# Attention groups in another order and with other lags on every engine, statistics eight groups ahead, and head 3 compared straight from PSUM on VectorE

## The chip, the cores and the metric

The kernel runs on one core of one Trainium2 chip. The metric is the device time of one execution in microseconds (us).

## What is computed

A residual block over x of 32 graphs, 256 nodes, 128 features: a layer norm, graph attention with four heads, an elu and a residual sum, then a second layer norm, a feed-forward layer with a gelu, and for each node the one of eight experts that the gate ranks first.

```python
Wh = jnp.einsum('bnf,hfd->bhnd', x, W)          # x is layer-normed
ei = jnp.einsum('bhnd,hd->bhn', Wh, a1)
ej = jnp.einsum('bhnd,hd->bhn', Wh, a2)
e = ei[:, :, :, None] + ej[:, :, None, :]
e = jnp.where(e > 0, e, ALPHA * e)
e = jnp.where(adj[None, None] > 0, e, MASK_VAL)
att = jax.nn.softmax(e, axis=-1)
h = jnp.einsum('bhij,bhjd->bhid', att, Wh)
...
x = x + elu(h)
x = x + ffn(layernorm(x))                       # top-1 of 8 experts
```

## The kernel before

The 8192 nodes are 64 tiles of 128, taken in 16 groups of four tiles (two graphs). The program has three stages: attention over the 16 groups, phase 2 (second layer norm, hidden layer, gate, and a scattered store of each row into its expert's list), and a last stage that reads the lists and computes the chosen expert. The change lies in attention and in its seam with phase 2.

Each engine runs its own list of bodies, written out by hand as pairs (lag, body) and unrolled by `run_stages`: in iteration t the engine runs every body in the list's order, each for group t - lag. Engines meet through semaphores alone, so the order in a list decides what queues behind a body that waits. At the seam `run_stages` interleaves: after attention's iteration 16 it alternates one ending iteration of attention with one beginning iteration of phase 2, until the largest lag of that engine's list is served.

For a group n the work passes through these bodies. VectorE's `stats_of` takes means and variances. GpSimd's `rstd_of` and `normalise` write `xn`. TensorE's `transposes` and ScalarE's `xT_out` make `xTs`; `project` (L616) writes `Wh` and the scores to PSUM. VectorE's `e_out` copies the scores to `eh` and takes `emax`, then `guard_rows` (TensorE), `guard_max` (VectorE), `guard_back` (TensorE) and `guard_args` (VectorE, ending in `held`, L806) give the guarded exponents. ScalarE's `exps` feeds VectorE's `V_out`, which writes `V` from PSUM; `V_high` (ScalarE, `Vhi`) and `V_low` (GpSimd, `Vlo`, L414) split it. Apart from that, for each head the matmul of `ei_heads` (L638) broadcasts the scores of 512 nodes over PSUM, ScalarE's `steep_heads` (L535, four activations per head) turns them into a steep relu, and `C_heads` on VectorE (L814) takes the minimum with the mask: `C` is 1 where the score sum is positive and the nodes are adjacent. `sum_tiles` (TensorE) multiplies `C` with `Vhi` and `Vlo`; `divide` and `invert` (VectorE), `h_out` (GpSimd, `hh`), `relu_h`, `exp_h`, `x_plus_relu` (GpSimd, `xr`) and `add_elu` finish. The elu's pieces and `h_out` make the tail of the chain. `project` of a group waits for `V_out` of the group before, since both use the PSUM tile of `Wh`.

In phase 2, GpSimd's `put` (L465) issues four indirect stores for a group, and `rstd_of2` (`p_veps`, L456, and the power, L458) the second norm's factors; VectorE's `normalise2` is L888, ScalarE's `high_part` writes `xT_hi`, `gelu` is L553, and `logits_out` L560. In the last stage VectorE's L1196 adds an expert's result, read from PSUM, to the row.

## Time and profile before

| | |
|---|---|
| time, median of 3 runs | 527.12 us (526.44 to 527.46) |
| the profiled execution's own time | 528.42 us |
| its span, first to last instruction | 526.7 us |
| attention | about 0 to 237 us of the span |
| phase 2, then the last stage | to about 350 us, then 371 to 526.7 us |
| busy: TensorE, VectorE, ScalarE, GpSimd | 369.3, 376.0, 305.2, 299.8 us |
| granted TensorE clock, mean | 0.934 of full speed |

A program's time is a little above its span, as there is some time ahead of the first and behind the last instruction. Busy time says how full an engine is, not whether it sets the end; for that the order of instructions in one iteration and the idle time ahead of each have to be read.

### The profile page before, as it was taken

How to read it: one execution, taken by the hardware profiler on the slowest of the kernel's cores; microseconds unless marked ns; L12 is line 12 of the kernel's file. 1: busy time of each engine (PE TensorE's matmuls, PEld its weight loads, DVE VectorE, ACT ScalarE, POOL GpSimd, SP SyncE). 2: the span in 40 equal slices, each digit the busy share in tenths (PEclk: the TensorE clock that was granted, in tenths of full speed). 3: DMA queues.
4: the chain of work that ended last, by engine and by line, in shares of the span. 5: the costliest groups of instructions: out<-in, count | busy, mean ns of one | idle time of the engine just before them, and what ended most of it. 6: DMA issues, size and time to landing. Idle time of an engine off the chain costs nothing. (4 is left out here: it accounts for less than half of the span.)

```text
span 526.7 us, 12035 instructions
## 1 busy us (share of the span) xinstructions
PE 369.3 (70%) x3469; PEld 240.8 (46%) x3470; DVE 376.0 (71%) x1201; ACT 305.2 (58%) x635; POOL 299.8 (57%) x365
## 2 busy tenths in 40 slices
PE   0686666666666666755978888750299999999980
PEld 0354444444444444442534444430156666667660
DVE  4277778888888888878777878864277878777840
ACT  1286786666666666624755566610086677777740
POOL 3346666666666666343378788675005555555552
PEclk9999999999999999966999999955589999999995
DMA  8300000000000000000011111112212222222210
GB/s 207 88 22 21 21 21 22 21 20 20 21 20 20 25 0 1 1 0 1 7 43 43 39 43 42 36 48 77 47 37 73 74 72 76 75 66 73 72 35 0
DMA packets 27718, 21.46 MB, mean 41 GB/s; under 512 B 5520, under 2 KB 24469, under 8 KB 27684
## 3 DMA queue, kind: packets, MB, share of 16 engines
q1 hardware_dynamic: 20336, 9.73, 7.4%
q0 software_dynamic: 4352, 8.53, 4.8%
q10 hardware_dynamic: 2996, 2.79, 2.1%
q8 instruction: 16, 0.26, 0.2%
q14 instruction: 18, 0.15, 0.1%
HBM read 11.91 MB, written 9.65 MB: 41 GB/s over the span
## 5 line engine op out<-in xcount | busy, mean ns | idle before, releaser
L535 ACT ACTIVATE steep<-psum,eh 128x256 bf16<-128x256 f32 x256 | 100.5, 486 | 64.2 <-PE psum L638 59.7
L1069 POOL DMA_INDIRECT out<-yo,idx_out x72 | 70.9, 984 | 83.9 <-DVE yo L1196 67.4
L465 POOL DMA_INDIRECT lists<-x_all,place x64 | 67.0, 1046 | 22.5 <-issue 22.2
L814 DVE TENSOR_TENSOR C<-steep,mask 128x1024 bf16<-128x1024 bf16 x64 | 61.8, 966 | 21.3 <-ACT steep L535 21.3
L638 PE MATMUL psum<-xTs,Wa1rep 128*128 128x512 f32 x128 | 64.5, 627 | 0.0
L1091 ACT ACTIVATE psum<-psum,b_sb 128x512 f32<-128x512 f32 x72 | 46.5, 662 | 30.2 <-PE psum L1124 30.0
L1146 PE MATMUL psum<-Wd_lo,H_hi 128*128 x288 | 59.4, 222 | 1.9 <-DVE H_lo L1183 1.8
L1148 PE MATMUL psum<-Wd_hi,H_lo 128*128 x288 | 58.6, 218 | 0.0
L1147 PE MATMUL psum<-Wd_hi,H_hi 128*128 x288 | 58.5, 218 | 0.0
L1183 DVE TENSOR_TENSOR H_lo<-psum,H_hi 128x512 f16<-128x512 f32 x72 | 47.8, 685 | 14.5 <-ACT H_hi L1098 14.4
L553 ACT ACTIVATE H<-psum,b_sb 128x512 f32<-128x512 f32 x64 | 42.4, 688 | 22.6 <-PE psum L691 22.5
L414 POOL TENSOR_TENSOR Vlo<-V,Vhi 128x1056 f16<-128x1056 f32 x16 | 35.0, 2185 | 33.3 <-ACT Vhi L516 33.3
L421 POOL TENSOR_TENSOR xr<-x_all,hr 128x512 f32<-128x512 f32 x16 | 21.0, 1310 | 41.2 <-issue 35.2
L1098 ACT ACTIVATE H_hi<-psum 128x512 f16<-128x512 f32 x72 | 41.0, 600 | 0.6
L658 PE MATMUL psum<-Vhi,C 128*128 128x66 f16 x512 | 41.0, 196 | 0.0
L658 PE MATMUL psum<-Vlo,C 128*128 128x66 f16 x512 | 40.9, 196 | 0.0
L616 PE MATMUL psum<-Wcat,xTs 128*128 128x140 f32 x128 | 21.1, 313 | 24.2 <-DVE V L826 23.5
L1172 DVE TENSOR_SCALAR xn<-xg 128x128 f32<-128x128 f32 x72 | 23.2, 372 | 19.1 <-DMA xg<-lists 18.7
L658 PEld LDWEIGHTS psum<-Vhi,C 128*128 128x128 bf16 x512 | 36.7, 99 | 0.0
L658 PEld LDWEIGHTS psum<-Vlo,C 128*128 128x128 bf16 x512 | 34.8, 99 | 0.0
L1124 PE MATMUL psum<-p_xT_lo,W_hi 128*128 128x512 f16 x72 | 28.5, 395 | 7.3 <-issue 3.2
L689 PE MATMUL psum<-xT_lo,W_hi 128*128 128x512 f16 x64 | 25.1, 391 | 10.8 <-DVE xT_lo L894 10.8
(157 smaller groups left out, 1002.5 us busy)
## 6 DMA issues: line engine op xcount, KB each, us to landing
xg<-lists SPq DMA_DIRECT2D x72, 66.0 KB, 1.9
x_all<-in_x SPq DMA_DIRECT2D x16, 256.0 KB, 2.9
out<-yo,idx_out POOLq DMA_INDIRECT x72, 2.3
lists<-x_all,place POOLq DMA_INDIRECT x64, 2.4
lists<-nobody SPq DMA_DIRECT2D x5, 66.0 KB, 2.8
lists<-nobody ACTq DMA_DIRECT2D x4, 66.0 KB
adj_i<-in_adj SPq DMA_DIRECT2D x1, 256.0 KB, 5.4
W_sb<-in_L_ffn_W ACTq DMA_DIRECT2D x1, 256.0 KB
```

Source lines behind the costliest of these rows:

```text
L465: pool.indirect_dma_start(out=lists[:, :], out_offset=bass.IndirectOffsetOnAxis(ap=place[G.p][:, q:q + 1], axis=0), in_=x_all[:, G.n * Q + ...
L535: last = act.activation(steep[h % 2][:, b, jt, :], ei_ps[h][:, b * N:(b + 1) * N], ACT.Relu, bias=eh[G.p][:, 2, JT * b + jt, h:h + 1], sca ...
L553: act.activation(H_sb[G.p][:, k, :], h_ps[k][:], ACT.Gelu, bias=b1_sb[:, k:k + 1], scale=1.0 / W_SCALE).then_inc(s2_gelu, 1)
L638: pe.matmul(ei_ps[h][:], Wa1rep[:, h, :], xTs[G.p][:], start=True, stop=True).then_inc(s_ei, 1)
L658: last = pe.matmul(dst[:, h, :, :].rearrange("p t d -> p (t d)"), C[G.p][:, h, b, jt, i_cols], v[:, JT * b + jt, h, :, :].rearrange("p t d ...
L814: dve.tensor_tensor(C[G.p][:, h].rearrange("p b t i -> p b (t i)"), steep[h % 2][:].rearrange("p b t i -> p b (t i)"), mask[:].rearrange(" ...
L1069: pool.indirect_dma_start(out=out[:, :], out_offset=bass.IndirectOffsetOnAxis(ap=idx_out[G.p][:, q:q + 1], axis=0), in_=yo[G.p][:, q, :], ...
L1091: act.activation(h_ps[k][:], h_ps[k][:], ACT.Gelu, bias=b1_sb[:, k:k + 1], scale=1.0 / W_SCALE).then_inc(s4_gelu, 1)
L1146: pe.matmul(y, H_hi[G.p][tile], W_low, start=(k == 0), stop=False)
L1147: pe.matmul(y, H_hi[G.p][tile], W_high, start=False, stop=False)
L1148: pe.matmul(y, H_lo[G.p][tile], W_high, start=False, stop=False)
L1183: dve.tensor_tensor(H_lo[G.p][:, k, :], h_ps[k][:], H_hi[G.p][:, k, :], ALU.subtract).then_inc(s4_Hlo, 1)
```

## The change

The lists of all four compute engines get another order and other lags; the largest lag goes from 5 to 6 on VectorE and from 4 to 5 on ScalarE and GpSimd. Each head gets its own semaphore (`s_ei[h]`, `s_steep[h]`, `s_C[h]`), so that heads can go in any order (1 of an older group, then 0, 3 and 2). Head 3 no longer passes through ScalarE: VectorE compares the PSUM scores with the negated score of the other node and multiplies with the mask, in four `scalar_tensor_tensor` of 256 columns. The statistics of groups 0 to 7 are taken ahead of the first iteration and then those of group t + 8 in iteration t; all x is loaded at the start from SyncE's queue, ahead of the weights `W1` and `Wd`, whose loads move there from ScalarE's queue. The factors of the layer norm are worked out in five batches instead of once a group. `Vlo` is made in two halves. `exps` writes straight into `V`, so that a copy falls away. VectorE's attention is unrolled in full; TensorE's and ScalarE's loop begins at iteration 8 instead of 6.

```diff
 SCALE_LN = 10 * 0.6931471805599453
-START1 = 6
+START1 = 8
+AHEAD = 8
+DIRECT = (3,)
...
+                load_x(0)
                 with nc.allow_non_contiguous_dma(reason="small weights, once"):
                     sp.dma_start(Wcat[:, 0:F].rearrange("p (h d) -> p h d", h=H),
                                  W.rearrange("h f d -> f h d")).then_inc(s_wa_in, 16)
-
-                def load_x(G):
...
-                run_stages(sp, Phase(GROUPS, 2, 4, [(0, load_x)]))
+                sp.dma_start(adj_i[:], adj.rearrange("(t p) j -> p t j", p=P)).then_inc(s_adj, 16)
+                for n in range(1, GROUPS):
+                    load_x(n)
+                sp.dma_start(W1_sb[:], W1[:, :]).then_inc(s_w, 16)
+                for half in range(2):
+                    sp.dma_start(Wd_sb[:, half * 16:(half + 1) * 16, :],
+                                 Wd[half * 4:(half + 1) * 4].rearrange("e (k p) c -> p (e k) c", p=P)
+                                 ).then_inc(s_w, 16)
...
-                    pool.wait_ge(s_lnshift, G.n + 1)
+                    for batch, (first, _) in enumerate(BATCHES):
+                        if G.n == (first if first < AHEAD else first - 3):
+                            rstd_of(batch)
+                    pool.wait_ge(s_lnshift, 1 + sum(first <= G.n for first, _ in BATCHES[1:]))
                     if from_group(G, 2):
                         wait_apart(pool, s_xT, G.n - 1, s_passed)
...
+                def V_low(b):
+
+                    def body(G):
+                        pool.wait_ge(s_V, 2 * (G.n + 1))
+                        pool.wait_ge(s_Vhi, G.n + 1)
+                        if b == 0 and from_group(G, 2):
+                            wait_apart(pool, s_agg, Q * (G.n - 1), s_passed)
+                        two, flat = slice(JT * b, JT * (b + 1)), "p q h t d -> p (q h t d)"
+                        pool.tensor_tensor(Vlo[G.p][:, two].rearrange(flat), V[G.p][:, two].rearrange(flat),
+                                           Vhi[G.p][:, two].rearrange(flat), ALU.subtract).then_inc(s_Vlo, 1)
+                    return body
 
...
                            Phase(GROUPS, 2, GROUPS, [
-                    (4, x_plus_relu), (2, V_low), (0, rstd_of), (0, normalise), (3, h_out)]),
+                    (1, normalise), (5, h_out), (3, V_low(1)), (5, x_plus_relu), (2, V_low(0))]),
...
                     if from_group(G, 2):
                         act.wait_ge(s_num, Q // 2 * (G.n - 1))
-                    act.activation(ex[G.p][:, 0], shifted[G.p][:, 0], ACT.Exp, bias=scale_ln[:])
-                    act.activation(ex[G.p][:, 1], shifted[G.p][:, 0], ACT.Exp, bias=scale_ln[:], scale=0.2)
-                    act.activation(ex[G.p][:, 2], held[G.p][:], ACT.Exp, scale=-0.8).then_inc(s_ex, 1)
+                    act.activation(V[G.p][:, :, :, 0, D], shifted[G.p][:, 0], ACT.Exp, bias=scale_ln[:])
+                    act.activation(V[G.p][:, :, :, 1, D], shifted[G.p][:, 0], ACT.Exp, bias=scale_ln[:], scale=0.2)
...
                            Phase(GROUPS, 2, START1, [
-                    (2, steep_heads((0,))), (2, exps), (1, xT_out), (2, steep_heads((1,))), (2, V_high),
-                    (2, steep_heads((2, 3))), (4, exp_h), (1, split_weights)]),
+                    (2, steep_head(0)), (3, steep_head(1)), (2, exps), (5, exp_h), (2, steep_head(2)), (1, xT_out),
+                    (2, V_high), (1, split_weights)]),
...
                            Phase(GROUPS, 2, START1, [
-                    (1, transposes), (3, sum_tiles((0, 1))), (1, project), (2, ei_heads((2, 3))),
-                    (1, guard_rows), (3, sum_tiles((2, 3))), (1, guard_back), (1, ei_heads((0, 1)))]),
+                    (1, transposes), (3, sum_tiles((0, 1))), (2, ei_head(1)), (1, project), (1, ei_head(0)),
+                    (3, sum_tiles((2, 3))), (1, guard_rows), (1, ei_head(3)), (1, guard_back), (1, ei_head(2))]),
...
+                for n in range(1, AHEAD):
+                    stats_of(Group(n, n // 2, n % 2))
...
-                            dve.wait_ge(s_steep, H * G.n + h + 1)
+                        if h in DIRECT:
+                            dve.wait_ge(s_ei[h], G.n + 1)
+                            dve.wait_ge(s_eh, G.n + 1)
+                            for b in range(GB):
+                                for jt in range(JT):
+                                    last = dve.scalar_tensor_tensor(
+                                        C[G.p][:, h, b, jt, :], ei_ps[h][:, b * N:(b + 1) * N],
+                                        eh[G.p][:, 2, JT * b + jt, h:h + 1], mask[:, jt, :], ALU.is_gt, ALU.mult)
+                            last.then_inc(s_C[h], 1)
+                        else:
+                            dve.wait_ge(s_steep[h], G.n + 1)
                             dve.tensor_tensor(C[G.p][:, h].rearrange("p b t i -> p b (t i)"),
                                               steep[h % 2][:].rearrange("p b t i -> p b (t i)"),
                                               mask[:].rearrange("p t i -> p (t i)").unsqueeze(1).broadcast_to([P, GB, JT * N]),
-                                              ALU.min).then_inc(s_C, 1)
+                                              ALU.min).then_inc(s_C[h], 1)
                     return body
...
                     Wh = Wh_ps[:, :, 0:F].rearrange("p q (h d) -> p q h d", h=H)
                     for t in range(2):
                         dve.tensor_tensor(V[G.p][:, :, :, t, 0:D], Wh,
-                                          ex[G.p][:, t].unsqueeze(3).broadcast_to([P, Q, H, D]), ALU.mult)
-                    dve.tensor_copy(V[G.p][:, :, :, :, D], ex[G.p][:, 0:2].rearrange("p t q h -> p q h t")
-                                    ).then_inc(s_V, 1)
+                                          V[G.p][:, :, :, t, D].unsqueeze(3).broadcast_to([P, Q, H, D]), ALU.mult
+                                          ).then_inc(s_V, 1)
 
...
-                           Phase(GROUPS, 2, START1, [
-                    (2, C_heads((0,))), (4, relu_h), (2, V_out), (3, divide(0)), (0, stats_of), (2, C_heads((1,))),
-                    (1, e_out), (5, add_elu), (3, divide(1)), (3, invert), (1, guard_max), (2, C_heads((2,))),
-                    (1, guard_args), (2, C_heads((3,)))]),
+                           Phase(GROUPS, 2, GROUPS, [
+                    (-AHEAD, stats_of), (3, C_head(1)), (5, relu_h), (2, V_out), (6, add_elu), (2, C_head(2)),
+                    (3, divide(0)), (1, e_out), (4, invert), (2, C_head(3)), (1, guard_max), (3, divide(1)),
+                    (1, guard_args), (1, C_head(0))]),
```

On VectorE a middle iteration reads like this before, from head 3's `C` of one group and, as the next iteration begins, head 0's of the next (together the first row) to the elu's end (the last):

```order
L814 TENSOR_TENSOR C<-steep,mask 128x1024 x2
L850 TENSOR_SCALAR hr<-hh 128x512
L824 TENSOR_TENSOR V<-psum,ex 128x16x32 x2
L826 COPY V<-ex 128x32
L836 TENSOR_TENSOR rB<-psum,ex 128x264
L840 TENSOR_TENSOR num<-psum,rB 128x264
L776 BN_STATS stats<-x_all 128x6 x4
L780 BN_AGGR mv<-stats 128x2 x4
L814 TENSOR_TENSOR C<-steep,mask 128x1024
L785 COPY eh<-psum 128x48
L789 TENSOR_TENSOR emax<-eh 128x8
L856 SCALAR_TENSOR_TENSOR x_all<-eh_exp,xr 128x4x128
```

The same engine in a middle iteration with no statistics left, as it is now, from head 0's `C` and, as the next iteration begins, head 1's (together the first row) to the guard's maximum:

```order
L860 TENSOR_TENSOR C<-steep,mask 128x1024 x2
L895 TENSOR_SCALAR hr<-hh 128x512
L870 TENSOR_TENSOR V<-psum,V 128x16x32 x2
L901 SCALAR_TENSOR_TENSOR x_all<-eh_exp,xr 128x4x128
L860 TENSOR_TENSOR C<-steep,mask 128x1024
L881 TENSOR_TENSOR rB<-psum,ex_held 128x264
L885 TENSOR_TENSOR num<-psum,rB 128x264
L822 COPY eh<-psum 128x48
L826 TENSOR_TENSOR emax<-eh 128x8
L891 RECIPROCAL rden<-num 128x16
L854 SCALAR_TENSOR_TENSOR C<-psum,eh,mask 128x256 x4
L831 TENSOR_REDUCE gmax<-psum 8x1
```

The first two `C` stand side by side now, `V` comes third, the elu and head 2 stand between `V` and the scores' copy, and head 3 is the row of four comparisons from PSUM; statistics stand in iterations 0 to 7 only.

On ScalarE the seam with phase 2 (`xT_hi` and `H` belong to phase 2, `eh_exp` to attention's elu) reads before:

```order
L522 ACTIVATE eh_exp<-hh 128x512 x2
L546 ACTIVATE xT_hi<-psum 128x512
L522 ACTIVATE eh_exp<-hh 128x512
L553 ACT_TABLE_LOAD
L553 ACTIVATE H<-psum,b_sb 128x512 x4
L546 ACTIVATE xT_hi<-psum 128x512
L553 ACTIVATE H<-psum,b_sb 128x512 x4
L546 ACTIVATE xT_hi<-psum 128x512
```

and now:

```order
L534 ACTIVATE eh_exp<-hh 128x512
L562 ACTIVATE xT_hi<-psum 128x512
L534 ACTIVATE eh_exp<-hh 128x512
L569 ACT_TABLE_LOAD
L569 ACTIVATE H<-psum,b_sb 128x512 x4
L562 ACTIVATE xT_hi<-psum 128x512
L534 ACT_TABLE_LOAD
L534 ACTIVATE eh_exp<-hh 128x512
L569 ACT_TABLE_LOAD
L569 ACTIVATE H<-psum,b_sb 128x512 x4
```

One exponential of attention stands behind phase 2's first gelu now, with a table load on either side of it.

On GpSimd the seam (`p_veps` is phase 2's, `Vlo`, `hh` and `xr` are attention's) reads before:

```order
L414 TENSOR_TENSOR Vlo<-V,Vhi 128x1056
L429 TENSOR_TENSOR hh<-num,rden 128x512
L456 TENSOR_SCALAR p_veps<-x_all 128x4
L458 TENSOR_TENSOR x_all<-p_veps,mhalf 128x4
L421 TENSOR_TENSOR xr<-x_all,hr 128x512
L429 TENSOR_TENSOR hh<-num,rden 128x512
```

and now:

```order
L429 TENSOR_TENSOR Vlo<-V,Vhi 128x528
L472 TENSOR_SCALAR p_veps<-x_all 128x4
L474 TENSOR_TENSOR x_all<-p_veps,mhalf 128x4
L445 TENSOR_TENSOR hh<-num,rden 128x512
L429 TENSOR_TENSOR Vlo<-V,Vhi 128x528
L437 TENSOR_TENSOR xr<-x_all,hr 128x512
L472 TENSOR_SCALAR p_veps<-x_all 128x4
L474 TENSOR_TENSOR x_all<-p_veps,mhalf 128x4
L445 TENSOR_TENSOR hh<-num,rden 128x512
L437 TENSOR_TENSOR xr<-x_all,hr 128x512
```

The last half of `Vlo` and `hh` and `xr` of three groups stand behind phase 2's first factors now, where it was one `hh` and two `xr` before; the factors wait for phase 2's first statistics on VectorE.

## Rows read from the trace of the kernel before

**Rows 1.** Busy time by window: PE, PEld, DVE, ACT, POOL, then clock.

```profile
35.90:220.00 184.10, 123.77 (x1464) 87.78 (x1462) 147.50 (x381) 125.62 (x312) 116.04 (x145) 1.00 0.06 17
```

**Rows 2.** Page, part 5: busy and mean ns, then idle ahead and releaser.

```profile
L535 ACT ACTIVATE steep<-psum,eh 128x256 bf16<-128x256 f32 x256 | 100.5, 486 | 64.2 <-PE psum L638 59.7
...
L465 POOL DMA_INDIRECT lists<-x_all,place x64 | 67.0, 1046 | 22.5 <-issue 22.2
L814 DVE TENSOR_TENSOR C<-steep,mask 128x1024 bf16<-128x1024 bf16 x64 | 61.8, 966 | 21.3 <-ACT steep L535 21.3
```

**Rows 3.** VectorE in order of time, one iteration: start, us, instruction, idle.

```profile
128.30 0.69 DVE L814 TENSOR_TENSOR C<-steep,mask 128x1024 bf16<-128x1024 bf16 x1 [1.16 <-ACT steep L535]
...
129.24 1.28 DVE L824 TENSOR_TENSOR V<-psum,ex 128x512 f32<-128x512 f32 x2
130.44 0.38 DVE L826 COPY V<-ex 128x32 f32<-128x32 f32 x1
...
131.53 0.86 DVE L776 BATCH_NORM_STATS2 stats<-x_all 128x6 f32 x4
...
132.85 2.05 DVE L814 TENSOR_TENSOR C<-steep,mask 128x1024 bf16<-128x1024 bf16 x1
134.82 0.20 DVE L785 COPY eh<-psum 128x48 f32<-128x48 f32 x1
...
135.27 0.69 DVE L856 SCALAR_TENSOR_TENSOR x_all<-eh_exp,xr 128x512 f32 x1
137.03 0.43 DVE L836 TENSOR_TENSOR rB<-psum,ex 128x264 f32<-128x264 f32 x1 [1.07 <-PE psum L658]
```

**Rows 4.** The line of held on VectorE: duration ns min/median/max.

```profile
L806 DVE TENSOR_SCALAR held<-shifted x16: 174/826/828, 21.1 to 217.6; 128x16 f32<-128x16 f32 x16
```

**Rows 5.** GpSimd in order of time, the same iteration.

```profile
125.03 1.48 POOL L429 TENSOR_TENSOR hh<-num,rden 128x512 f32<-128x512 f32 x1
129.49 1.28 POOL L421 TENSOR_TENSOR xr<-x_all,hr 128x512 f32<-128x512 f32 x1 [2.98 <-issue]
132.17 2.18 POOL L414 TENSOR_TENSOR Vlo<-V,Vhi 128x1056 f16<-128x1056 f32 x1 [1.40 <-ACT Vhi L516]
...
136.66 1.75 POOL L405 TENSOR_SCALAR xn<-x_all,rstd,shift 128x128 f32<-128x128 f32 x4 [0.24 <-POOL shift L398]
```

**Rows 6.** TensorE in order of time, the same iteration.

```profile
130.97 1.19 PE L616 MATMUL psum<-Wcat,xTs 128*128 128x140 f32 x8 [1.72 <-DVE V L826]
132.00 1.88 PE L638 MATMUL psum<-xTs,Wa1rep 128*128 128x512 f32 x4
135.27 0.27 PE L623 MATMUL psum<-ident,emax 128*8 128x128 f32 x1 [1.40 <-DVE emax L789]
```

**Rows 7.** ScalarE in order of time, first steep of the iteration.

```profile
126.69 1.57 ACT L535 ACTIVATE steep<-psum,eh 128x256 bf16<-128x256 f32 x4 [2.95 <-PE psum L638]
```

**Rows 8.** VectorE at the start: first statistics, head 0's C of group 1.

```profile
9.69 0.86 DVE L776 BATCH_NORM_STATS2 stats<-x_all 128x6 f32<-128x128 f32 x4
...
35.92 0.69 DVE L814 TENSOR_TENSOR C<-steep,mask 128x1024 bf16<-128x1024 bf16 x1 [1.71 <-ACT steep L535]
```

**Rows 9.** Page, part 2: rate of all DMA in 40 equal slices of the span.

```profile
GB/s 207 88 22 21 21 21 22 21 20 20 21 20 20 25 0 1 1 0 1 7 43 43 39 43 42 36 48 77 47 37 73 74 72 76 75 66 73 72 35 0
```

**Rows 10.** VectorE at the end: last iteration, first normalising of phase 2.

```profile
220.05 0.69 DVE L814 TENSOR_TENSOR C<-steep,mask 128x1024 bf16<-128x1024 bf16 x1 [1.07 <-ACT steep L535]
...
221.00 1.28 DVE L824 TENSOR_TENSOR V<-psum,ex 128x512 f32<-128x512 f32 x2
...
237.55 1.80 DVE L888 TENSOR_SCALAR p_xn<-x_all 128x128 f32<-128x128 f32 x4
```

**Rows 11.** ScalarE at the seam: table load, first logits.

```profile
241.75 1.28 ACT L553 ACT_TABLE_LOAD   x1
...
252.62 0.69 ACT L560 ACTIVATE lgT<-psum,bg_sb 128x512 f32<-128x512 f32 x1 [0.29 <-PE psum L702]
```

**Rows 12.** VectorE L1196, a scalar_tensor_tensor from PSUM: duration ns min/median/max.

```profile
L1196 DVE SCALAR_TENSOR_TENSOR yo<-psum,xg x72: 337/343/353, 389.8 to 513.1; 128x128 f32<-128x128 f32 x72
```

More of the change, by code:

```diff
@@ L212, in build @@
         s_adj = sem("adj_loaded")
-        s_x = [sem("x_loaded0"), sem("x_loaded1")]
+        s_x = [sem(f"x_loaded{n}") for n in range(GROUPS)]
         s_const = sem("constants_ready")
@@ L229, in build @@
         s_wh = sem("wh_ready")
-        s_ei = sem("ei_broadcast")
+        s_ei = [sem(f"ei_broadcast{h}") for h in range(H)]
         s_eh = sem("e_in_sbuf")
@@ L243, in build @@
         s_Vlo = sem("V_low_part")
-        s_steep = sem("steep_of_heads")
-        s_C = sem("C_of_heads")
+        s_steep = [sem(f"steep_of_head{h}") for h in range(H)]
+        s_C = [sem(f"C_of_head{h}") for h in range(H)]
         s_agg = sem("sums_of_tiles")
@@ L490, in _ @@
                                   bd.rearrange("(o e) c -> o (e c)", o=1)).then_inc(s_w, 16)
-                for half in range(2):
-                    act.dma_start(Wd_sb[:, half * 16:(half + 1) * 16, :],
-                                  Wd[half * 4:(half + 1) * 4].rearrange("e (k p) c -> p (e k) c", p=P)
-                                  ).then_inc(s_w, 16)
                 def xT_out(G):
@@ L498, in xT_out @@
                     if from_group(G, 2):
-                        act.wait_ge(s_ei, H * (G.n - 1))
+                        act.wait_ge(s_wh, G.n - 1)
+                        for h in range(H):
+                            act.wait_ge(s_ei[h], G.n - 1)
                     act.activation(xTs[G.p][:], xT_ps[:], ACT.Copy).then_inc(s_xTs, 1)
@@ L749, in _, with stats_of @@
             def _(dve):
+                def stats_of(G):
+                    dve.wait_ge(s_x[G.n], 16)
+                    for q in range(Q):
+                        last = dve.bn_stats(stats[G.p][:, q, :], x_all[:, G.n * Q + q, 0:F])
+                    last.then_inc(s_bn, 1)
+                    dve.wait_ge(s_bn, G.n + 1)
+                    for q in range(Q):
+                        last = dve.bn_aggr(mv[:, G.n * Q + q, :], stats[G.p][:, q, :])
+                    last.then_inc(s_mv, 1)
+                stats_of(Group(0, 0, 0))
                 dve.wait_ge(s_adj, 16)
                 dve.tensor_scalar(adj_f[:], adj_i[:], 0.0, None, ALU.is_gt).then_inc(s_adjf, 1)
-                dve.wait_ge(s_const, 5)
-                dve.tensor_reduce(strips[:], ident[:].rearrange("p (k e) -> p e k", k=KC)[:, 0:E, :], AX.X, ALU.add
-                                  ).then_inc(s_strips, 1)
                 dve.wait_ge(s_wa_in, 32)
@@ L765, in _ @@
                 dve.wait_ge(s_wa, 2)
-                dve.tensor_scalar(Wcat[:, F + 2 * H:], Wcat[:, F:F + H], STEEP, None, ALU.mult).then_inc(s_wa, 1)
+                for h in range(H):
+                    last = dve.tensor_scalar(Wcat[:, F + 2 * H + h:F + 2 * H + h + 1], Wcat[:, F + h:F + h + 1],
+                                             -1.0 if h in DIRECT else STEEP, None, ALU.mult)
+                last.then_inc(s_wa, 1)
                 dve.tensor_copy(Wa1rep[:], Wcat[:, F + H:F + 2 * H].unsqueeze(2).broadcast_to([P, H, P])
```

159 lines of the change are left out of this document (82 added, 77 removed).

## The prediction

> **What bounds the kernel now.** I read the busy times of the middle of attention first. That window holds 184.10 us [rows 1]; it runs from head 0's C of group 1 at 35.92 to that of group 15 at 220.05 [rows 8, 10], so it is 14 iterations of 13.15 us. Divided by 14, TensorE is busy 8.8 us of an iteration, VectorE 10.5, ScalarE 9.0 and GpSimd 8.3. None is full, so the period is a ring through several engines, and the page agrees: steep on ScalarE idled 59.7 us for TensorE, and C on VectorE 21.3 us for steep [rows 2]. Next comes the order of time on VectorE, to see what of its 13.15 us is work. It waits 1.16 us for steep and 1.07 us for the sums. Head 1's C takes 2.05 us where head 0's takes 0.69 [rows 3]; GpSimd's Vlo runs from 132.17 to 134.35 [rows 5], and the C ends some 0.55 us after that, so 1.36 us of it is a stall behind Vlo. The row of held takes 0.826 us where its minimum is 0.174 [rows 4], another 0.65 us, behind hh. What is left is VectorE's own work: 13.15 - 1.16 - 1.07 - 1.36 - 0.65 = 8.9 us. The ring is V (ends 130.52), project at 130.97, head 1's C that stalls, the scores' copy only at 134.82 [rows 3, 6], then the guard on TensorE and VectorE by turns with half of the sums between, the scores' matmul (1.88 us for two heads, [rows 6]), steep after 2.95 us of idle [rows 7], C, and V again.
>
> **The change, part by part: VectorE's work.** Neighbouring rows overlap by 0.08 us (V begins at 129.24, lasts 1.28, and the copy begins at 130.44 [rows 3]), which I take off. The copy (0.30 net) and one C (0.61 net) go. Head 3's four comparisons from PSUM are in no row. From below, V's rate gives 0.32 us for 256 columns (1.28 for 1024); from above, the scalar_tensor_tensor of 128 columns takes 0.343 us [rows 12] and 128 more columns at V's rate 0.16, together 0.50. I take 0.39, nearer V's as both read PSUM and the length is in between: 1.56 us in all, 1.3 to 2.0 as bounds. The work of an iteration is 8.9 - 0.61 - 0.30 + 1.56 = 9.55 us, of which statistics are 1.32 (131.53 to 132.85, [rows 3]). They now fall in iterations 0 to 7 alone; later ones hold 8.25 us.
>
> **The waits that the new order leaves.** I lay out an iteration without statistics, with head 1's C at 0. VectorE: C, relu and V end at 2.15; elu, head 2's C and a divide at 4.3; the scores' copy at 4.5, emax, invert, head 3 to 6.6 or so, the guard's maximum, the other divide, the guard's arguments, head 0's C. TensorE: the first half of the sums starts behind C at 0.75 and takes some 1.45 (between the guard's transpose at 135.27 and the divide at 137.03 lie 1.76 with the 0.27 of the transpose, [rows 3, 6]), head 1's scores to 3.1 (0.9 each), project to 4.15, so the copy at 4.3 waits for nothing; head 0's scores to 5.1, the second half of the sums to 6.5, the transpose to 6.75, head 3 to 7.7, the guard back to 8.0. In between VectorE waits 0.25 in all. ScalarE has three steeps left (4.5 us), and starts head 0's at 5.5, ahead of its C by 1.4 and more; it ends each other step 0.3 to 0.6 us before it is wanted. On GpSimd the half Vlo (1.1, half of 2.18 in [rows 5]) follows Vhi at 3.8 to 4.9, then xn 1.75, hh (1.48, of which I put 0.4 down to the C that stood before it), the other half at about 7.7 to 8.8, and xr 1.28. Against these, emax stalls 0.45 us and held 0.5 us; head 1's C no longer does, and head 3 reads PSUM and the mask, like V, which passed beside xr unstalled [rows 3, 5]. So 8.25 + 0.25 + 0.45 + 0.5 = 9.45 us, and I add 0.35 for the three batches of factors that fall in the middle (2 us each on GpSimd) and for what such a layout misses: 9.8 us. With statistics it is 1.32 more, but less is added: 10.9. The elu chain gets one lag more and costs nothing while it is full, since its bodies find their inputs an iteration old.
>
> **Start.** Statistics began at 9.69 [rows 8]; group 0's now come first, so that the mask ends about 1.0 later, at 10.7. Seven groups of 1.30 (0.86 and the aggregation, less the overlap) and two in iterations 0 and 1 bring the first scores' copy to 22.6. Their x is no limit: ten groups of 0.262 MB and 0.33 MB of small inputs take 14 us at 207 GB/s [rows 9]. The guard's chain on a cold TensorE and head 0's C end at 27.0. Iterations 2 and 3 lack old groups but wait for the ring: 8.6 and 9.8 by the same layout. Iteration 4 begins at 45.4.
>
> **Middle.** Iterations 4 to 7 take 4 x 10.9 = 43.6, 8 to 16 take 9 x 9.8 = 88.2: iteration 17 begins at 177.2, and its V, that of group 15, at 178.1. Before, it began at 221.00 [rows 10]. Gain 42.9 us.
>
> **Seam.** From V of group 15 to phase 2's first normalising it is 16.55 us before (221.00 to 237.55, [rows 10]). Now VectorE's own work is 5.95 to the end of iteration 17 and 2.4 for phase 2's first bodies; then GpSimd does the factors (1.3), hh (1.45) and the last half of Vlo (1.1) before the last sums can run, with the two divides behind: some 8.2. That is 16.55 again: no difference. Behind it the last exponential stands after phase 2's first gelu, with two more table loads of 1.28 us [rows 11] on ScalarE, and each of the last three hh behind phase 2's factors. The logits at 252.62 [rows 11] would come 3.0 us later by 2.6 of loads and the wait for hh; bounds 1 and 5. A delay here stays, as phase 2's period is GpSimd's: four stores of 1.046 [rows 2] and 1.3 of factors. So 3.0 us lost.
>
> The Trainium skill (ScalarE: Activation LUTs, What ACT_TABLE_LOAD costs) counts a drain of about 1.38 us on top of each load. By it the two loads would cost 5.3 instead of 2.6, and the time would be 2.7 us later; the row at 241.75 shows 1.28 alone, and cannot tell, as the engine waits for TensorE behind it.
>
> **Sum.** -42.9 + 3.0 = -39.9. On the profiled execution's own 528.42 (1.7 above its span, as before) this gives 488.5; it stands 1.3 above the median of 527.12, so I predict 487.2.
>
> **Rivals.** (1) The stalls behind GpSimd come back whole. The new order puts five two-input rows of VectorE (C of heads 0, 1 and 2, elu, emax) and held beside four of GpSimd in a period that is shorter than 10 us, and my layout leaves head 1's C only 0.2 us from the second half of Vlo and head 2's C 0.5 from the first. If both are met, at up to 1.1 each, and in half of the iterations, the period is 1.1 longer in 14 iterations: +15, 502. For it speak the 2.05 and 0.826 [rows 3, 4]; against it that each GpSimd row is now short. The Trainium skill (SBUF — State Buffer, Who interferes with whom) calls the shared port pair an exclusive lock that a VectorE instruction with two SBUF inputs and a reading GpSimd instruction hold against each other in full; by that rule, the trace agrees: C ended just after Vlo.
>
> (2) The layout is too slow: the stalls miss and the engines fall into step at VectorE's bare work. Then 8.4 to 9.0 without statistics and 9.8 with them: 9 x 1.1 + 4 x 1.1 = 14 less, 473. TensorE's 8.8 busy us speak against going below that.
>
> (3) The other side: head 3 on VectorE costs what steep and C cost together. The gain is 39.9 us over 16 groups, 2.5 a group, so from 1.01 us for one comparison on (0.39 + 2.5/4) the change loses. At 1.2 us each it is 16 x 3.24 = 52 us more, 539. No row of this width comes near: V takes 0.64 for twice the columns.
>
> (4) The reordering does nothing, as the ring from V through project, guard and exponentials is one iteration long in both. The period stays 13.15, the start costs 2 and the seam 3: 532. Against it: its own links (V, project, copy, guard, exponentials) sum to under 6 us, and the rest of 13.15 was queueing.
>
> **How the numbers follow.** Forecast 0.52 (479 to 496), rival 1 0.23, rival 2 0.17, rival 3 0.03, rival 4 0.05. The range of 0.8 reaches over rivals 1 and 2 in most of their width: 470 to 506; the comparison's bounds (-4 to +7) and the seam's (-2 to +2) lie in it. A measurement tells 0.2% (1 us) from no change; faster 0.92, within it 0.01, slower 0.07.
>
> **What would show it.** Right: V every 9.8 us after iteration 8 and 10.9 before; head 3's rows at 0.39 apart; head 1's C under 0.75; emax or held at 0.6 and more; the first scores' copy at 22 to 23; two more table loads, and the first logits about 3 us later after group 15's V. Wrong: a long idle of VectorE for TensorE or steep in each iteration, C of heads 0 to 2 above 1 us, or x landing after its statistics are due.

## The result, and the profile after

The changed kernel takes 489.12 us (median of 4 runs, 488.27 to 490.22), the kernel before 527.26 us (4 runs, 526.44 to 527.46): ratio 0.9281, 95% interval 0.9259 to 0.9302. The forecast was 487.2 us, with a range of 470 to 506. By the medians the gain is 38.1 us, where 39.9 were forecast. The profiled execution took 489.1 us, its span is 487.4.

The busy times of the middle, in the columns of [rows 1], from V of group 1 to V of group 15, 14 periods:

```profile
36.91:179.23 142.32, 124.59 (x1441) 85.55 (x1442) 125.51 (x337) 103.10 (x254) 97.27 (x117) 0.99 0.01 1
```

An iteration is 10.17 us where it was 13.15. TensorE has about the same work as in [rows 1], VectorE 22.0 us less in the whole stretch, ScalarE 22.5 less. TensorE is busy for 88% of the stretch now.

The order of time on VectorE in one iteration without statistics (start, length, instruction, idle ahead of it and its releaser) answers to [rows 3]:

```profile
130.97 1.28 DVE L860 TENSOR_TENSOR C<-steep,mask 128x1024 bf16<-128x1024 bf16 x2
...
132.51 1.27 DVE L870 TENSOR_TENSOR V<-psum,V 128x512 f32<-128x512 f32 x2
133.71 0.87 DVE L901 SCALAR_TENSOR_TENSOR x_all<-eh_exp,xr 128x512 f32<-128x512 f32 x1
134.50 0.68 DVE L860 TENSOR_TENSOR C<-steep,mask 128x1024 bf16<-128x1024 bf16 x1
...
136.10 0.21 DVE L822 COPY eh<-psum 128x48 f32<-128x48 f32 x1
136.34 0.24 DVE L826 TENSOR_TENSOR emax<-eh 128x8 f32<-128x8 f32 x1
...
136.68 1.57 DVE L854 SCALAR_TENSOR_TENSOR C<-psum,eh,mask 128x256 bf16<-128x256 f32 x4
138.51 0.28 DVE L831 TENSOR_REDUCE gmax<-psum 8x1 f32<-8x128 f32 x1 [0.27 <-PE psum L639]
...
139.84 0.17 DVE L838 TENSOR_TENSOR shifted<-eh,psum 128x16 f32<-128x16 f32 x1 [0.24 <-PE psum L644]
...
140.05 0.42 DVE L843 TENSOR_SCALAR held<-shifted 128x16 f32<-128x16 f32 x1
```

The iteration's period is 9.41 us (V at 132.51 and again at 141.92). No `C` is stalled (two take 1.28), the 1.16 and 1.07 us of idle of [rows 3] are 0.27 and 0.24, and `held` stalls 0.25 us where it was 0.65 [rows 4]. Head 3's four comparisons take 1.57 us.

The same engine where a batch of factors fell into the iteration, and GpSimd at the same place:

```profile
112.50 1.40 DVE L895 TENSOR_SCALAR hr<-hh 128x512 f32<-128x512 f32 x1 [2.57 <-POOL hh L445]
113.82 1.28 DVE L870 TENSOR_TENSOR V<-psum,V 128x512 f32<-128x512 f32 x2
```

```profile
105.46 2.93 POOL L404 TENSOR_TENSOR rstd<-veps,mhalf 128x16 f32<-128x16 f32 x1
...
108.68 2.77 POOL L417 TENSOR_SCALAR xn<-x_all,rstd,shift 128x128 f32<-128x128 f32 x4
111.42 1.04 POOL L445 TENSOR_TENSOR hh<-num,rden 128x512 f32<-128x512 f32 x1
112.43 1.19 POOL L429 TENSOR_TENSOR Vlo<-V,Vhi 128x528 f16<-128x528 f32 x1
```

The power over 16 columns takes 2.93 us, `xn` stands behind it, `hh` behind `xn`, and VectorE's `hr` idles 2.57 us for `hh`, then stalls 1.0 us beside the half of `Vlo`. Such a batch falls into three iterations of the middle, two of them with statistics. From V to V they are 12.81, 12.46 and 12.79 us long; their neighbours with statistics are 10.00 to 10.26, those without 9.41. Together the three are 8.4 us longer than their neighbours.

ScalarE at the seam answers to [rows 11]:

```profile
199.62 0.60 ACT L562 ACTIVATE xT_hi<-psum 128x512 f16<-128x512 f32 x1 [8.37 <-PE psum L701]
202.27 0.63 ACT L534 ACTIVATE eh_exp<-hh 128x512 f32<-128x512 f32 x1 [2.06 <-POOL hh L445]
202.92 1.28 ACT L569 ACT_TABLE_LOAD   x1
...
206.98 0.59 ACT L562 ACTIVATE xT_hi<-psum 128x512 f16<-128x512 f32 x1
207.59 1.28 ACT L534 ACT_TABLE_LOAD   x1
209.18 0.63 ACT L534 ACTIVATE eh_exp<-hh 128x512 f32<-128x512 f32 x1 [0.31 <-POOL hh L445]
209.83 1.28 ACT L569 ACT_TABLE_LOAD   x1
211.12 2.42 ACT L569 ACTIVATE H<-psum,b_sb 128x512 f32<-128x512 f32 x4
...
213.96 0.69 ACT L576 ACTIVATE lgT<-psum,bg_sb 128x512 f32<-128x512 f32 x1
```

V of group 15 begins at 179.23, so the first logits come 34.73 us behind it; before, it was 31.62 (221.00 to 252.62, [rows 10, 11]).

### The profile page after: what moved, and what is told of

The parts are those of the page before. It is cut to its first block and busy times, and to the rows that moved or that the text cites. A ratio compares the mean times of both kernels' runs of the same rounds, so it can differ in the third digit from the quotient of the medians.

```text
span 487.4 us, 11876 instructions
## 1 busy us (share of the span) xinstructions
PE 370.0 (76%) x3469; PEld 237.6 (49%) x3470; DVE 364.6 (75%) x1236; ACT 282.2 (58%) x571; POOL 281.5 (58%) x337
## 5 line engine op out<-in xcount | busy, mean ns | idle before, releaser
L551 ACT ACTIVATE steep<-psum,eh 128x256 bf16<-128x256 f32 x192 | 73.2, 481 | 30.2 <-PE psum L663 20.6
L481 POOL DMA_INDIRECT lists<-x_all,place x64 | 65.5, 1024 | 22.2 <-issue 22.2
L663 PE MATMUL psum<-xTs,Wa1rep 128*128 128x512 f32 x128 | 72.9, 652 | 2.6 <-DVE C L854 2.4
L429 POOL TENSOR_TENSOR Vlo<-V,Vhi 128x528 f16<-128x528 f32 x32 | 37.9, 1186 | 38.0 <-ACT Vhi L528 38.0
L680 PE MATMUL psum<-Vhi,negmask 128*128 128x132 f16 x128 | 22.9, 230 | 18.3 <-issue 9.4
L1192 PEld LDWEIGHTS psum<-Wd_hi,H_hi 128*128 128x128 f16 x288 | 28.4, 99 | 10.1
```

The costliest lines, as they stand in the source:

```text
L481: pool.indirect_dma_start(out=lists[:, :], out_offset=bass.IndirectOffsetOnAxis(ap=place[G.p][:, q:q + 1], axis=0), in_=x_all[:, G.n * Q + ...
L551: last = act.activation(steep[h % 2][:, b, jt, :], ei_ps[h][:, b * N:(b + 1) * N], ACT.Relu, bias=eh[G.p][:, 2, JT * b + jt, h:h + 1], sca ...
L663: pe.matmul(ei_ps[h][:], Wa1rep[:, h, :], xTs[G.p][:], start=True, stop=True).then_inc(s_ei[h], 1)
L1192: pe.matmul(y, H_hi[G.p][tile], W_high, start=False, stop=False)
```

## The experiments

Each kernel was timed beside the kernel before on one chip, and its ratio is to that. The experiments stand on three chips, on which the median of the kernel before was 526.9 to 527.2 us (527.26 in the result above), so two experiments are compared by their medians, and differences under about 1 us between them mean little. A period is the distance of two V on VectorE. The diffs are against the changed kernel, but for one, and show the telling lines only.

**The order and lags, without the comparison and the early statistics.** The new lists, but head 3 through ScalarE again (with a third `steep` buffer), statistics two groups ahead and factors once a group. The halved `Vlo`, the copy that fell away, the semaphores of single heads and the early loads of x stay as in the changed kernel, so that it is not the order by itself.

```diff
-AHEAD = 8
-DIRECT = (3,)
-BATCHES = ((0, 1), (1, 4), (4, 8), (8, 12), (12, 16))
+AHEAD = 2
+DIRECT = ()
+BATCHES = tuple((n, n + 1) for n in range(16))
...
```

> The new order and lags alone: head 3 goes through ScalarE again (with a steep buffer of its own), statistics run two groups ahead, factors are taken once a group. Theory 1 (the gain is the queueing in the ring, taken away by order and lags; head 3 and early statistics are small): VectorE's own work is 8.6 us an iteration, ScalarE's 9.0, with some stalls a period of about 10.3, so 495 to 505 us. Rival 2 (the gain is ScalarE's relief by head 3): the period stays near 12, 515 to 525 us. Rival 3 (the gain is that statistics come early): also 515 us and more.

Measured: 511.93 us (511.09 to 512.91), ratio 0.972 (0.9689 to 0.9752). It gains 15 us, less than the theory said (22 to 32) and a little more than the rivals did. Period 12.4. VectorE there:

```profile
141.07 1.40 DVE L891 TENSOR_SCALAR hr<-hh 128x512 f32<-128x512 f32 x1 [1.80 <-POOL hh L445]
...
148.18 0.28 DVE L827 TENSOR_REDUCE gmax<-psum 8x1 f32<-8x128 f32 x1 [1.29 <-PE psum L635]
```

It waits for `hh`, which stands behind 1.9 us of factors, and for the guard.

**All but the direct comparison.** As the changed kernel, but `DIRECT = ()`.

> The changed kernel with head 3 through ScalarE again (own steep buffer), all else kept. Theory 1: VectorE has 0.65 us less in an iteration, ScalarE 1.45 more, which nearly fills it; the two about cancel, 485 to 495 us. Rival 2 (head 3 carries the gain): 503 us or more.

Measured: 501.82 us (501.59 to 502.9), ratio 0.9522 (0.9495 to 0.9548); 12.7 us above the changed kernel, nearer the rival than the theory. Period 10.57, although VectorE has about 0.9 us less work than in the changed kernel (a `C` of 0.69 for 1.57). ScalarE's fourth steep was put between `xT_out` and `Vhi` and delays `Vhi`, so that `Vlo` begins 3.93 us after V instead of 2.87. `hh` begins 7.7 us after V instead of 5.7: 1.1 of that is the later `Vlo`, the rest are longer rows of GpSimd ahead of it. A fourth steep in another place was not tried. VectorE waits for `hh` and then stalls:

```profile
138.75 1.40 DVE L891 TENSOR_SCALAR hr<-hh 128x512 f32<-128x512 f32 x1 [0.94 <-POOL hh L445]
140.07 1.27 DVE L866 TENSOR_TENSOR V<-psum,V 128x512 f32<-128x512 f32 x2
```

**All but the early statistics.** As the changed kernel, but `AHEAD = 2` and factors once a group.

> The changed kernel with statistics two groups ahead instead of eight, and factors once a group ahead of its normalising, as in the kernel before. Theory 1: the statistics' work is the same wherever it stands; the three long batches of factors (iterations of 12.5 to 12.8 us in the changed kernel's trace, against 9.4 or 10.2) go, -8 us, but 1.9 us ahead of each xn pushes hh and the second half of Vlo onto C and relu, +0.6 to 1.2 in 14 iterations; together 488 to 498 us. Rival 3 (early statistics carry the gain): 505 us or more.

Measured: 504.46 us (500.68 to 507.6), ratio 0.9569 (0.9504 to 0.9633). The median lies between theory and rival, and the upper runs lie in the rival's band. The batches of factors changed together with the statistics, so it tells the worth of both. Period 12.2 with statistics, 11.0 without. The 2 us of factors ahead of `xn` push `hh` and the half of `Vlo` onto VectorE's rows:

```profile
135.76 1.01 DVE L843 TENSOR_SCALAR held<-shifted 128x16 f32<-128x16 f32 x1
136.69 1.75 DVE L860 TENSOR_TENSOR C<-steep,mask 128x1024 bf16<-128x1024 bf16 x1
```

These are 0.17 and 0.69 when nothing meets them.

**The direct comparison alone**, in the order of before; the diff is against the kernel before.

```diff
+DIRECT = (3,)
...
+                            if h in DIRECT:
+                                continue
...
```

> The kernel before with one part alone: head 3 compared from PSUM on VectorE, old order, lags, statistics and Vlo. Theory 1: VectorE gets 0.65 us more in each iteration and stands in the ring, ScalarE's relief is off it: 530 to 538 us, slower than the kernel before. Rival 2: 505 to 517 us.

Measured: 526.68 us (524.99 to 528.28), ratio 0.9996 (0.9977 to 1.0014): no change, which neither expected. Period 13.25, as before. The trace shows why:

```profile
139.16 0.83 DVE L818 TENSOR_SCALAR held<-shifted 128x16 f32<-128x16 f32 x1
139.91 1.65 DVE L829 SCALAR_TENSOR_TENSOR C<-psum,eh,mask 128x256 bf16<-128x256 f32 x4
141.67 0.69 DVE L835 TENSOR_TENSOR C<-steep,mask 128x1024 bf16<-128x1024 bf16 x1
```

In the old order VectorE waited about 1.1 us for steep at this point (the 1.16 of [rows 3]), and head 3's `C` had stood ahead of that wait. The 0.96 us that the comparison is longer fill the wait, and the ring around them is unchanged. ScalarE's freed time turns into idle time: ahead of this steep it waits 4.81 us for TensorE, where it was 2.88 (2.95 in [rows 7]):

```profile
140.06 1.57 ACT L538 ACTIVATE steep<-psum,eh 128x256 bf16<-128x256 f32 x4 [4.81 <-PE psum L646]
```

**Vlo in one piece.**

```diff
-                        two, flat = slice(JT * b, JT * (b + 1)), "p q h t d -> p (q h t d)"
+                        two, flat = slice(0, Q), "p q h t d -> p (q h t d)"
...
-                    (1, normalise), (5, h_out), (3, V_low(1)), (5, x_plus_relu), (2, V_low(0))]),
+                    (1, normalise), (5, h_out), (5, x_plus_relu), (2, V_low(0))]),
```

> The changed kernel with Vlo again in one piece of 1056 columns (some 2.2 us) where its first half stands, and TensorE waiting for the whole of it; nothing else moves. Theory (a GpSimd row holds up a two-input row of VectorE for the whole of its length, so its length and place matter): the long Vlo ends 1.0 us later, and VectorE's emax or invert behind it stall by about as much, and xn and hh with it reach into held and head 0's C; 0.5 to 1.2 us an iteration, 496 to 508 us. Rival: the halving only shared out the same work, and the gap of 1.73 us that the other half leaves makes up for it: no change, 487 to 491.

Measured: 500.3 us (499.03 to 500.37), ratio 0.9485 (0.9446 to 0.9525): the theory holds. Period 10.16. On GpSimd the row is 2.19 us from 153.78 on. VectorE pays for it at `emax`, 1.34 us where it was 0.24, and waits 0.36 us longer for the guard, while smaller waits fall away:

```profile
154.65 1.34 DVE L826 TENSOR_TENSOR emax<-eh 128x8 f32<-128x8 f32 x1
...
159.25 0.17 DVE L838 TENSOR_TENSOR shifted<-eh,psum 128x16 f32<-128x16 f32 x1 [0.60 <-PE psum L644]
```

**Small batches in GpSimd's gap.** Groups 4 to 15 in six batches of two, made where GpSimd idled 1.73 us ahead of `xr`.

```diff
-BATCHES = ((0, 1), (1, 4), (4, 8), (8, 12), (12, 16))
+BATCHES = ((0, 1), (1, 4), (4, 6), (6, 8), (8, 10), (10, 12), (12, 14), (14, 16))
...
-                    (1, normalise), (5, h_out), (3, V_low(1)), (5, x_plus_relu), (2, V_low(0))]),
+                    (1, normalise), (5, h_out), (3, V_low(1)), (0, factors), (5, x_plus_relu), (2, V_low(0))]),
...
```

> The changed kernel with the factors of groups 4 to 15 made in six batches of two groups instead of three of four, each in the gap that GpSimd has between the second half of Vlo and xr (1.73 us idle) instead of ahead of xn. In the trace of the changed kernel the three large batches make three iterations of 12.81, 12.46 and 12.79 us where their neighbours take 10.1, 10.1 and 9.41, some 8.4 us together. Theory: these batches are the whole of what its middle lost against the forecast layout; a power over 8 columns takes about 1.7 us (1.04 for 4, 2.94 for 16), a batch 2.5 to 2.7, of which the gap takes 1.7, and the rest delays only xr, for which nothing waits for another iteration. So no V spacing above 10.4, and 8.4 less, plus 0 to 2 for the six delays: 481 us (480 to 483). Rival: GpSimd is so tight that any factor work shifts Vlo and hh, wherever it stands; six batches of 2.6 cost 15.6 less the idle they meet, and the time stays at 487 or more.

Measured: 483.46 us (483.15 to 484.07), ratio 0.9175 (0.9137 to 0.9212): 5.7 us better than the changed kernel, just outside the theory's 480 to 483. The size of a batch and its place were changed together, so their shares are not parted. The three long iterations are gone; each of the three small batches behind iteration 8 costs 0.7 (10.12 where its neighbours are 9.43):

```profile
135.43 1.85 POOL L404 TENSOR_TENSOR rstd<-veps,mhalf 128x8 f32<-128x8 f32 x1
137.36 0.25 POOL L407 TENSOR_TENSOR shift<-mneg,rstd 128x8 f32<-128x8 f32 x1
137.57 1.72 POOL L442 TENSOR_TENSOR xr<-x_all,hr 128x512 f32<-128x512 f32 x1
139.25 1.18 POOL L434 TENSOR_TENSOR Vlo<-V,Vhi 128x528 f16<-128x528 f32 x1
```

`Vlo` begins 0.7 us late and is met by `emax` (0.97 us).

**The batches cut in two bodies**, one in either gap (`factors_begin` before `Vlo`, `factors_end` before `xr`).

```diff
+                    (1, normalise), (5, h_out), (3, V_low(1)), (0, factors_end), (5, x_plus_relu),
+                    (0, factors_begin), (2, V_low(0))]),
...
```

> The batches of two groups again, but each cut in two bodies: the two small rows (veps, mneg) between xr and the first half of Vlo, where GpSimd idles 1.34 us, and the power with its shift in the gap of the next iteration between the second half of Vlo and xr, 1.73 us. With the batch in one gap (the run before, 483.5 us) its 3.45 us pushed the first half of Vlo 0.7 us back, which came down on VectorE's emax (0.97 us where it is 0.25), and six iterations of the middle were 10.1 long instead of 9.42. Theory (only what overflows the gaps costs, by way of Vlo): cut in two, nothing overflows by more than 0.2 us, so those iterations fall to 9.4 to 9.6: 479 to 481 us. Rival (small rows of GpSimd cost VectorE wherever they stand, as each is short of the port): no gain over 483.5, 482.5 to 485.

(The six iterations at 10.1 that this text speaks of were three; the others also held statistics.) Measured: 482.58 us (481.06 to 482.68), ratio 0.9141 (0.9114 to 0.9168). Behind iteration 8 the price of a batch falls to 0.33 us in two of three cases (periods 9.74 and 9.75) and to nearly nothing in the third (9.50, and 9.37 behind it), and V of group 15 comes 1.9 us earlier than with uncut batches, of which 0.1 to 0.5 stem from the start. The median lies on the rival's lower edge, above the theory's 481, so how much of the 1.9 us reaches the end is not settled by it: the profiled spans differ by 1.0.

**The seam: lists begun at another point of the cycle.** The lists of GpSimd (shown), ScalarE and VectorE are turned. The cyclic order within attention stays but for two bodies: `split_weights` on ScalarE, and `invert` on VectorE, which goes from ahead of head 3's comparison to behind head 0's `C`. The last `hh`, `Vlo` and exponentials come earlier against phase 2.

```diff
-                    (1, normalise), (5, h_out), (3, V_low(1)), (5, x_plus_relu), (2, V_low(0))]),
+                    (5, x_plus_relu), (2, V_low(0)), (0, normalise), (4, h_out), (2, V_low(1))]),
...
```

> The changed kernel with the lists of GpSimd, ScalarE and VectorE begun at another point of the same cycle: the order within attention stays the same, but what the seam interleaves changes. On GpSimd the last halves of Vlo and the last hh stand ahead of phase 2's factors, not behind them; on ScalarE the last exponentials move with their lag. Theory: the 3.1 us that the seam lost by the first logits (34.73 us behind V of group 15 where it was 31.62) is the waiting of hh and Vlo behind factors that wait for VectorE's second statistics, plus two table loads of 1.28. With the lists turned one pair of loads and the wait of hh go: first logits 30 to 32 us behind group 15's V, and 484 to 486.5 us. Rival: the seam's end is set by VectorE's own rows and by the stores of phase 2, and what is gained at the first logits is waited away by the second group: 488 to 490 us, no change.

Measured: 493.04 us (490.93 to 494.17), ratio 0.9342 (0.93 to 0.9384): 4 us slower than the changed kernel, against theory and rival. 2.9 us are lost before V of group 15, 1.9 behind it (first logits 36.60 us after it). The first part comes from the edit's side effect: `split_weights` had stayed at the end of ScalarE's list, which now is ahead of head 2's steep; one iteration without factors became 11.23 us, and two with statistics are 0.8 and 0.9 longer than in the changed kernel. One table load is left of three, and the logits are no earlier.

**Both at once.**

> Both edits together: factors in batches of two in GpSimd's gap, and the lists begun at another point of the cycle. If both theories hold and the places are apart (the middle of attention, and its end), the gains add: 8 and 3 to 5, so 476 to 479 us. If the seam is bound by phase 2, the time is that of the batches alone, 480 to 483. If both rivals hold, 487 to 490.

Measured: 486.1 us (485.52 to 487.73), ratio 0.9233 (0.9192 to 0.9274); first logits 35.26 us behind group 15's V. That is outside all three expectations: the gains do not add, as the turned lists have none.

**hh ahead of phase 2's factors.**

```diff
-                           Phase(GROUPS, 2, GROUPS, [(5, put), (0, rstd_of2)]))
+                           Phase(GROUPS, 2, GROUPS, [(1, rstd_of2), (5, put)]))
```

> The changed kernel with phase 2's list on GpSimd written from another point of its cycle (factors of one group, then stores of an older one, with the factors at lag 1): the same order within phase 2, but at the seam each of phase 2's first factors stands one of attention's iterations later, so that the last three hh stand ahead of them. Theory (the seam's loss has two parts: the last exponentials wait for hh, which waits behind factors, 1.8 us at the second xT_hi; and the table loads, 1.3 us of which show): the first part goes, and with it the 2.27 us that hr idles in the seam: first logits 32 to 33.5 us behind group 15's V instead of 34.73, 486.5 to 488 us. Rival (the seam is set by phase 2's own first normalising, and earlier hh only lets ScalarE idle longer for TensorE): the logits stay, 488.5 to 490.

Measured: 488.31 us (487.41 to 488.68), ratio 0.9255 (0.9229 to 0.9281). `hh` is no longer waited for by ScalarE at the seam, and the first logits come 34.14 us and the first store 42.51 us behind group 15's V, instead of 34.73 and 43.61. The theory's direction holds, at less than half its size, and the time alone (0.8 us less) does not part the two expectations:

```profile
198.25 0.62 ACT L534 ACTIVATE eh_exp<-hh 128x512 f32<-128x512 f32 x1
198.89 1.28 ACT L569 ACT_TABLE_LOAD   x1
200.70 0.69 ACT L569 ACTIVATE H<-psum,b_sb 128x512 f32<-128x512 f32 x1 [0.53 <-PE psum L718]
201.98 0.69 ACT L569 ACTIVATE H<-psum,b_sb 128x512 f32<-128x512 f32 x1 [0.59 <-PE psum L718]
```

The wait for `hh` has become one for TensorE's hidden layer, and VectorE's second `p_xn` now idles 2.33 us for the factors. The second hidden layer begins 27.89 us behind V, 1.23 earlier than in the changed kernel, but takes 4.3 us instead of 2.6, as eight of its twelve matmuls run near half clock (columns as in [rows 1]; the clock is the third number from the end):

```profile
206.40:209.80 3.40, 3.33 (x8) 1.20 (x9) 0.95 (x3) 3.36 (x5) 2.79 (x3) 0.51 0.00 0
```

So TensorE is done 0.4 us later than there, and the earlier `hh` gives little at the logits.

**Cut batches and hh ahead.**

> Both of the two edits before together. They lie in different places, so the gains should add: if both theories hold 477 to 479 us, if the seam's fails 479 to 481, if that of the cut batches fails 481 to 483.

Measured: 480.94 us (479.78 to 482.23), ratio 0.9118 (0.9089 to 0.9145), the lowest of all: 8.2 us under the changed kernel, and in the band that was expected if the seam's theory failed (479 to 481). Its interval overlaps that of the cut batches alone (482.58 us), so that the second edit's share, 1.1 us at the first store by the trace, is not told by the times.

**The same with the lists turned as well**, and the weights' rows put back behind `Vhi`.

> The kernel with both edits, and in addition attention's lists turned as in the earlier run that lost 4 us, with the splitting of the weights put back behind Vhi (it had come to stand ahead of head 2's steep, and one iteration there was 11.23 us instead of 9.4). The last hh, and so the last exponential, then stand one iteration earlier still, ahead of phase 2's first gelu, and one table load is left instead of three. Theory (loads cost what shows of them, 1.3 us, and the turned lists lost only by the weights' rows and by hh behind factors): first logits 31 to 32.5 us behind group 15's V, 476 to 478. Rival (the loads lie beside TensorE's hidden layer, which runs at half clock once it has idled, so that their place is taken by that): the same as without the turn, within 1 us, or later.

Measured: 484.35 us (483.75 to 484.57), ratio 0.918 (0.9155 to 0.9205): 3.4 us slower than without the turn, which is the rival's "or later". V of group 15 is as early as without it (172.51 against 172.39), so the weights' rows had been the loss in the middle. The first logits come 36.79 us behind it instead of 34.15, 2.6 us later. Most of that arises ahead of TensorE: on GpSimd one more `hh` stands ahead of the second group's factors now, VectorE's second normalising waits 3.50 us for them instead of 2.33, and the second hidden layer begins 29.68 us behind V instead of 27.89.

```profile
197.89 1.11 DVE L948 TENSOR_SCALAR p_xn<-x_all 128x128 f32<-128x128 f32 x4 [3.50 <-POOL x_all L488]
```

ScalarE, with one load:

```profile
197.20 1.28 ACT L584 ACT_TABLE_LOAD   x1
198.50 2.42 ACT L584 ACTIVATE H<-psum,b_sb 128x512 f32<-128x512 f32 x4
200.79 0.61 ACT L577 ACTIVATE xT_hi<-psum 128x512 f16<-128x512 f32 x1
203.69 0.69 ACT L584 ACTIVATE H<-psum,b_sb 128x512 f32<-128x512 f32 x1 [2.28 <-PE psum L733]
204.97 0.69 ACT L584 ACTIVATE H<-psum,b_sb 128x512 f32<-128x512 f32 x1 [0.59 <-PE psum L733]
```

The window of this stretch, and below it that of the second hidden layer in the changed kernel:

```profile
202.50:208.50 6.00, 6.00 (x20) 2.57 (x22) 2.84 (x13) 2.98 (x5) 3.05 (x5) 0.54 0.00 0
```

```profile
208.30:213.40 5.10, 3.92 (x24) 1.66 (x24) 4.07 (x14) 4.76 (x7) 2.40 (x2) 1.00 0.00 0
```

The granted clock is 0.54 of full speed, near the lower level of 1.2 GHz. Ahead of it TensorE had idled 0.67 us, done four transposes and idled 2.47 us for `xT_lo`. In the changed kernel it is 1.00, the level of 2.4 GHz; there TensorE had worked without a pause through the first hidden layer (201.10 to 206.20, at 0.50) and four transposes, then idled 1.55 us. One matmul of the hidden layer follows another by 0.43 us instead of 0.215, and the twelve take 5.1 us instead of 2.6. Against the kernel without the turn, where most of the twelve ran at half clock too and took 4.3 us, that is 0.8 us; with the 1.8 us of the later start it makes the 2.6 us.

## Why the prediction was right, and where it was not

**VectorE's work.** Forecast 0.39 us for one comparison of head 3, 1.56 for four. Measured 1.57 where nothing meets it; the median of one row, with its overlap of 0.08, is 0.469. The rival that this work costs too much falls. It does not decide by itself, though: alone in the old order it changes nothing (ratio 0.9996), in the new one it is worth 12.7, and 7.5 where the statistics are late (511.93 to 504.46). What it gives is ScalarE's freed 1.57 us; that this counts through the `Vhi` behind it is read from the trace, and no run moved the fourth steep to show it.

**The layout.** Forecast 9.45 us for an iteration with neither statistics nor factors; measured 9.41. Inside, the waits were forecast 0.25 and measured 0.5, the stalls of emax and held forecast 0.95 and measured about 0.3, and the elu stalls 0.2. The sum held, the parts less so. The first rival (stalls behind GpSimd come back) did not come true, but its mechanism is real: with `Vlo` in one piece the period is 0.75 longer and the kernel 11 us slower, and with factors ahead of `xn` a `C` takes 1.75 us. The second rival (bare VectorE work, 8.4 to 9.0) falls; the fourth (the reordering does nothing) holds that the period stays at 13.15, and falls by the 12.4 and the 15 us of the first experiment. How much of those is order and how much the halved `Vlo` and the missing copy is not parted: the halved `Vlo` is worth 11 us in the changed kernel, and was not tried in the order of before.

**Statistics.** Forecast 10.9 us for the iterations that have them, measured 10.00 to 10.26 where no batch falls. The rows take 1.2 us, but the iteration is only 0.7 longer; the rest fills waits.

**The mis-sized term.** I gave each of the nine iterations after the eighth 0.35 us for the batches of factors and what the layout misses, taking a batch at 2 us: 3.2 us in all. The four before got 0.13 each, although two of the three batches fall there. A batch takes 3.6 us, since the power takes 2.93 us over 16 columns and 1.04 over four, and it costs 2.3 to 3.4 where it falls: 8.4 us. The trace of before had the short form alone, and I carried its time over to a form four times as wide. The error of about 5 us was made up for, by luck, by the statistics, forecast about 3 us too dear, and by smaller terms, so that iterations 4 to 16 sum to 133.1 us against a forecast of 131.8. Small batches in GpSimd's gap bear the term out: 5.7 us come back.

**Start.** Forecast 22.6 for the first scores' copy and 45.4 for iteration 4; measured 21.55 and 45.14. The aggregation follows its statistics by 0.03 us instead of 0.15, and a group costs 1.17 instead of 1.30. Most of the 1.05 us is given back: iterations 2 and 3 take 9.6 and 10.0 us, forecast 8.6 and 9.8.

**Seam.** Forecast 16.55 us from group 15's V to the first normalising, the same as before; measured 18.01 (179.23 to 197.24). Missed: VectorE's `hr` stands ahead of the second divide and idles 2.27 us for an `hh` that stands behind phase 2's factors.

```profile
190.62 1.39 DVE L895 TENSOR_SCALAR hr<-hh 128x512 f32<-128x512 f32 x1 [2.27 <-POOL hh L445]
```

With `hh` ahead of them it is 16.80. Forecast for the logits 3.0 us later, measured 3.1; but I put 2.6 of these down to table loads and 0.4 to the wait for `hh`. By the trace ScalarE reaches the second `xT_hi` 1.8 us later than before (27.75 us behind V instead of 25.99), all of it ahead of the two added loads, and the way from there to the logits is 1.35 longer. That the two parts sum to the forecast is luck: the wait was taken far too small, and the loads at twice what they cost here. ScalarE begins the second gelu 2.77 us behind TensorE's first matmul for it (211.12 against 208.35), where it was 0.86 before (249.22 against 248.36), so the two loads with the exponential between them cost at most 1.9 us at this point and 1.35 at the logits. Three kernels with a single load show no gain, but their lists differ in more than the loads, so what the loads cost elsewhere stays open. Their length is 1.28 us each; the gelu at 211.12 starts at once behind the load that ends at 211.11. The Trainium skill (ScalarE: Activation LUTs, What ACT_TABLE_LOAD costs) has a drain of about 1.38 us on top; in this trace nothing of that length stands between the exponential's end at 209.81, the load and the gelu.

**Sum.** Measured: V of group 15 comes 41.8 us earlier (forecast 42.9), the first store is 3.4 us later behind it, and from there to the end 1.0 us are gained: 39.3 of span. The forecast was 39.9. The near hit owes something to the errors that cancelled, in the middle and in the seam.

The stalls of `emax` and `C` follow the rule of the Trainium skill (SBUF — State Buffer, Who interferes with whom) that VectorE's rows with two SBUF inputs and GpSimd's reading rows exclude each other: `emax`, a row of 0.17 us, takes 1.34 beside the long `Vlo`, and the comparisons of head 3 and V, which read PSUM and one SBUF input, stay at 1.57 and 1.28 beside `xn` and `xr` in the same iteration.

## What to carry to other kernels

A change that frees an engine is worth what waits behind the freed rows in that order: here the same edit gave nothing in one order and 12.7 us in another. Taken one after the other, the new lists (with the halved `Vlo`) gave 15 us, the early statistics with their batches 10 and the comparison 13, together 38; in another sequence the shares are others, as the comparison gives 7.5 ahead of the statistics. A row that grows wider needs its time anew, not that of its narrow form; and small work goes where its engine idles, in pieces no longer than that gap. At a seam, a wait removed on one engine can come back as one on another: with `hh` ahead of the factors TensorE began 1.23 us earlier, and its half clock took the gain back.

## What the runs showed of the hardware that was not expected

- GpSimd's power has a steep price for its width: 1.04 us for 128x4, 1.66 to 2.21 for 128x8, 2.93 for 128x16.
- A one-input row, `hr` from SBUF to SBUF (0.41 us), takes 1.40 us where it starts together with a half of `Vlo`, and `held` (0.17) 1.01 beside `hh`. V from PSUM passes beside `xr` unstalled.
- A pause of TensorE can cost more than its length: behind four transposes and 2.47 us of idle, twelve matmuls ran near half clock and took 2.5 us longer. Behind 1.55 us of idle in the changed kernel, which followed 5.1 us of work without a pause, the clock stayed at 1.00.
